# Handing eight rows of every third slot to SyncE instead of two whole slots in a graph kernel

## The chip, the cores and the metric

The kernel runs on one core of a Trainium2 chip. Its engines are named here as in the profile: PE (TensorE), DVE (VectorE), ACT (ScalarE), POOL (GpSimd) and SP (SyncE); SPq is SyncE's queue of DMA issues. The metric is the device time of one execution in microseconds (us). The median of three runs of the kernel before is 2762.7 us (2762.46 to 2763.45).

## The reference

Four layers of message passing over one graph of 6250 nodes and 100000 edges, 128 features each. The edges are sorted by their destination. Cut to what matters:

```python
h = relu(layernorm(x))
for l in range(2):                                   # layers 0 and 1: with edge attributes
    msg = relu(h[src] + edge_attr)                   # a row of 128 floats for each edge
    agg = segment_sum(msg, dst)
    z = (h + agg) @ W1[l] + b1[l]
    z = relu(batchnorm(z) * gamma[l] + beta[l])
    h = relu(z @ W2[l] + b2[l])
x = x + h
h = relu(layernorm(x))
for l in range(2):                                   # layers 2 and 3: without edge attributes
    agg = segment_sum(h[src], dst)
    z = relu(((1 + eps[l]) * h + agg) @ wA[l].T + bA[l]) @ wB[l].T + bB[l]
    h = relu(z) if l == 0 else z
out = x + h
```

## The kernel before

Layers 0 and 1 take the edges in 49 turns each. A turn is four slots (u = 0 to 3) of 512 edges, an edge's place being one of 128 partitions and one of four columns j. Turns are numbered through both layers, n = 0 to 97, and `n % TURNS` is the place in the layer. In each turn:

- GpSimd gathers the node rows `h[src]` from a table in device memory into `xg`, which has two buffers (n % 2). One indirect DMA fetches a column j of a slot, 128 rows of 512 bytes, so a slot costs four and a turn sixteen (line 605). Ahead of each half turn it waits until the slots of two turns earlier in the same buffer have been summed (line 602).
- SyncE loads the edge attributes three turns ahead into the ring `ea` (load_turn, lines 479 and 483), after a wait for the scatter of the turn whose place in the ring comes free (line 521).
- ScalarE copies a slot of attributes into a bank of PSUM (line 680). VectorE adds the gathered rows to it: this is slot_sum, line 1012, and it counts in the semaphore `summed`. ScalarE applies the relu (line 685).
- VectorE makes one-hot matrices of the destinations (line 971), TensorE scatters the messages with them (line 1376), VectorE adds the window to the accumulator (line 924).
- Beside this, VectorE (line 999) and TensorE (line 1360) count the pairs of source and destination for layers 2 and 3, in units. ScalarE evicts a finished unit (line 672) and SyncE stores it (line 518).

Layers 2 and 3 multiply these counts with the node features (line 1397) and gather only the edges that are left over.

Two slots of a layer are not gathered by GpSimd: slot 2 of turns 25 and 48. SyncE prefetches them row by row into a buffer of their own, `row_slot`, six partitions in each turn, from turns 2 and 26 on (gather_rows, line 487). For a partition it reads the four indices into registers (line 500) and issues four DMAs of one row of 512 bytes (line 504). The sum of such a slot reads `row_slot` and waits for all its 512 rows (line 1009). After layer 1 the same buffer serves as `product` in the counted layers.

Each engine runs its own program in the order it is written in, and semaphores alone tie them together. SyncE's loop over the turns of a layer is lines 514 to 523: stores of finished units, edge load, rows.

Of the kernel before, what the change touches and what calls it, by code (L numbers as in the profile page):

```python
# [16 lines left out]
P = 128  # L17
NODES = 6250
EDGES = 100000
D = 128  # L20
EPP = 4
SUP = P * EPP
# [3 lines left out]
SLOTS = 4  # L26
TURNS = SUPERS // SLOTS
HALVES = (range(0, 2), range(2, SLOTS))
# [7 lines left out]
GROUPS = -(-BLOCKS // GB)  # L36
# [9 lines left out]
CW = 40  # L46
# [33 lines left out]
UPG = 12  # L80
KEPT = (LEFT_PAIRS + 1) * UPG
RING = 3
CELL_RING = 6
EDGE_TURNS = 2 * TURNS
RAW_TURNS = 2
ROW_SLOT = 2
ROW_TURNS = (25, TURNS - 1)
ROW_STARTS = (2, 26)
ROW_STEP = 6
RAW_CHUNKS = SLOTS * EPP  # L90

LAYER_UNITS = [min(range(UNITS), key=lambda k: abs(2 * UNIT_END[k] - CHUNKS)) + 1, UNITS]
# [20 lines left out]
    return [UNIT_OF[c] for c in chunks if c + 1 in UNIT_END]  # L113


def by_rows(n, u):

    return u == ROW_SLOT and n % TURNS in ROW_TURNS


def landed(n, u):

    return sum(not by_rows(t, u) for t in range(n % 2, n + 1, 2))


def hots(n):
# [41 lines left out]
def gnn_kernel(nc, x, src, dst, edge_attr, W1, b1, gamma, beta, W2, b2,  # L168
               w1a, b1a, w1b, b1b, eps1, w2a, b2a, w2b, b2b, eps2, out):
    with ExitStack() as ctx:  # L170
        ctx.enter_context(nc.allow_non_contiguous_dma(reason="columns of biases"))

        def sb(name, shape, dt=F32):
            return ctx.enter_context(nc.sbuf_tensor(name, shape, dt))

        def sem(name):
            return ctx.enter_context(nc.semaphore(name))
# [4 lines left out]
        table = nc.dram_tensor("node_table", [PADDED, D], F32, kind="Internal").ap()  # L182
# [34 lines left out]
        src_all = sb("src_all", [P, SUPERS + SLOTS, EPP], I32)  # L217
# [37 lines left out]
        xg = sb("xg", [P, 2, SLOTS, EPP, D])  # L255
# [11 lines left out]
        cells = cell_room[:, 0:CELL_RING * CB].rearrange("p (r c) -> p r c", c=CB)  # L267
        counts = [cell_room[:, 0:UPG * HALF_B * CW].rearrange("p (s c) -> p s c", s=UPG),
                  hid[:, :].bitcast(F16)[:, 0:UPG * (BLOCKS - HALF_B) * CW].rearrange("p (s c) -> p s c", s=UPG)]
        row_slot = sb("row_slot", [P, EPP * D])  # L270
        product = row_slot[:, 0:UPG * CW].rearrange("p (s c) -> p s c", s=UPG)
        count_out = sb("count_out", [P, 2, CB], F16)

        xp_room = sb("xp_room", [P, BLOCKS * PARTS * D], BF16)
# [19 lines left out]
        ea_stage = psG[:, 3, 0:EPP * D]  # L294
# [36 lines left out]
        table_written = sem("table_written")  # L331
# [26 lines left out]
        raw_centred = sem("raw_centred")  # L358
        raw_step = sem("raw_step")
        gathered = [[sem(f"gathered{q}_{u}") for u in range(SLOTS)] for q in range(2)]  # L360
        row_landed = [sem(f"row_landed{k}") for k in range(len(ROW_TURNS))]
        ea_staged = sem("ea_staged")
        ea_loaded = [sem(f"ea_loaded{t}") for t in range(RING)]
        summed = sem("summed")
# [75 lines left out]
        def _(sp):  # L440
# [43 lines left out]
                             edge_attr[e1:e1 + SUP, :].rearrange("(p j) d -> p (j d)", j=EPP)  # L484
                             ).then_inc(ea_loaded[t], 16)

            def gather_rows(layer, t):

                for k, (first, used) in enumerate(zip(ROW_STARTS, ROW_TURNS)):
                    p0 = (t - first) * ROW_STEP  # L490
                    if not 0 <= p0 < P:
                        continue
                    if t == first:
                        sp.wait_ge(table_written, 16 * GROUPS * (layer + 1))
                        if layer or k:
                            last = (layer * TURNS + ROW_TURNS[k - 1] - (0 if k else TURNS)) * SLOTS + ROW_SLOT
                            sp.wait_ge(summed, last + 1)
                    s = used * SLOTS + ROW_SLOT
                    for p in range(p0, min(p0 + ROW_STEP, P)):
                        _, rows = nc.values_load_multi_w_load_instructions(  # L500
                            src_all[p:p + 1, s, :], [mybir.EngineType.SP], min_val=0, max_val=NODES - 1,
                            skip_runtime_bounds_check_because="the load checks its address against the table itself")
                        for j, row in enumerate(rows):
                            sp.dma_start(row_slot[p:p + 1, j * D:(j + 1) * D],
                                         table[bass.DynSlice(row, 1), :]).then_inc(row_landed[k], 16)

            def store_table(version):

# [5 lines left out]
            def edges(layer):  # L514
                for n in range(layer * TURNS, (layer + 1) * TURNS):
                    for k in units_in(turn_chunks(n)):
                        sp.wait_ge(count_evicted, k + 1)
                        sp.dma_start(count_store[k], count_out[:, k % 2, :]).then_inc(count_stored[k % 2], 16)
                    if n + RING < EDGE_TURNS:

                        sp.wait_ge(scattered[n % 2], sp.snap(rounds * (n // 2 + 1) + 1))
                        load_turn(n + RING)
                    gather_rows(layer, n % TURNS)

            def load_half(layer, k, h):

# [48 lines left out]
        @block.gpsimd  # L575
        def _(pool):
            nc.gpsimd.memset(rows_x[:, BLOCKS - 1, :], 0.0).then_inc(pad_cleared, 1)
            nc.gpsimd.memset(acc[:, PADDED:ACC], 0.0).then_inc(consts_made, 1)
            nc.gpsimd.memset(small_eps[:, :], LN_EPS).then_inc(consts_made, 1)
            nc.gpsimd.memset(ident[:, :], 0.0).then_inc(consts_made, 1)  # L580
            pool.wait_ge(consts_made, 3)
            nc.gpsimd.affine_select(out=ident[:, :], in_=ident[:, :], compare_op=ALU.not_equal, fill=1.0,
                                    base=0, pattern=[[-1, P]], channel_multiplier=1).then_inc(consts_made, 1)
            nc.gpsimd.iota(iota_c[:, :], pattern=[[1, IOTA]], base=0, channel_multiplier=0).then_inc(more_consts, 1)
            nc.gpsimd.iota(round_off[:, :], pattern=[[WIN, BLOCKS + 1]], base=0, channel_multiplier=0,
                           allow_small_or_imprecise_dtypes=True).then_inc(more_consts, 1)
            nc.gpsimd.memset(ones_row[:, :], 1.0).then_inc(more_consts, 1)
            pool.wait_ge(src_ready, 2)
            for layer in range(2):

                if layer == 1:
                    pool.wait_ge(table_written, 16 * GROUPS * 2)
                for n in range(layer * TURNS, (layer + 1) * TURNS):
                    if n == RAW_TURNS:
                        pool.wait_ge(table_written, 16 * GROUPS)
                    for u in range(SLOTS):
                        if by_rows(n, u):
                            continue
                        h = u // len(HALVES[0])
                        if n >= 2 and u == min(v for v in HALVES[h] if not by_rows(n, v)):  # L600

                            pool.wait_ge(summed, (n - 2) * SLOTS + HALVES[h][-1] + 1)
                        for j in range(EPP):
                            s = (n % TURNS) * SLOTS + u
                            nc.gpsimd.indirect_dma_start(  # L605
                                xg[:, n % 2, u, j, :], None, x if n < RAW_TURNS else table,
                                bass.IndirectOffsetOnAxis(ap=src_all[:, s, j:j + 1], axis=0),
                            ).then_inc(gathered[n % 2][u], 16)
            rounds = load_rounds(pool)
            skipped, pairs, use = load_plan(pool)  # L610
            for layer in range(2, LAYERS):

                pool.wait_ge(table_written, 16 * GROUPS * (layer + 1))

                def turn(k, q):

                    m = pool.snap(k + uses_before(layer, q, pairs))

                    pool.wait_ge(idx_ready[q], pool.snap(k + groups_before(layer, pairs) + 1))

                    pool.wait_ge(reduced[q], pool.snap(m * rounds + 1))
                    pool.sem_inc(slots_opened, 1)
                    for u in range(SLOTS):
                        for j in range(EPP):
                            nc.gpsimd.indirect_dma_start(  # L625
                                xg[:, q, u, j, :], None, table,
                                bass.IndirectOffsetOnAxis(ap=idx[:, q, u, j:j + 1], axis=0),
                            ).then_inc(row_gathered[q][u // len(HALVES[0])], 16)

                with pool.Fori(0, pairs) as k:  # L630
                    turn(k, 0)
                    turn(k, 1)
                turn(pairs, 0)
# [197 lines left out]
        def _(dve):  # L831
# [171 lines left out]
            def slot_sum(n, u):  # L1003

                dve.wait_ge(ea_staged, (n - RAW_TURNS) * SLOTS + u + 1)
                rows = xg[:, n % 2, u, :, :].rearrange("p j d -> p (j d)")
                if by_rows(n, u):
                    k, rows = ROW_TURNS.index(n % TURNS), row_slot[:, :]
                    dve.wait_ge(row_landed[k], 16 * SUP * (n // TURNS + 1))
                else:  # L1010
                    dve.wait_ge(gathered[n % 2][u], 16 * EPP * landed(n, u))
                nc.vector.tensor_tensor(ea[:, n % RING, u, :, :].rearrange("p j d -> p (j d)"), ea_stage, rows,  # L1012
                                        ALU.add).then_inc(summed, 1)

            def edges(layer):
# [556 lines left out]
```

## Time and profile before

| | |
|---|---|
| median of three runs | 2762.7 us |
| the profiled execution | 2765.04 us |
| its span in the trace | 2763.1 us |
| POOL busy | 1931.7 us (70%) |
| PE busy | 1918.2 us (69%) |
| DVE busy | 1713.2 us (62%) |
| ACT busy | 744.4 us (27%) |
| granted TensorE clock, mean share of full speed | 0.844 |
| layer 0, first to last gather | 13.3 to 986.4 us |
| layer 1, first to last gather | 1041.3 to 2010.1 us |
| layers 2 and 3 | from there to the end |

Register, branch, semaphore and DMA-issuing instructions are not counted as busy, so SyncE has no busy time of its own in the profile. What it does is read from the timeline of its queue, SPq, where each row gives the start, the time from the first to the end of the last of a run of instructions of a line, and their count. A gather on POOL is counted as busy while GpSimd works on the instruction, not while its data travel.

### The profile page before, as it was taken

How to read it: one execution, taken by the hardware profiler on the slowest of the kernel's cores; microseconds unless marked ns; L12 is line 12 of the kernel's file. 1: busy time of each engine (PE TensorE's matmuls, PEld its weight loads, DVE VectorE, ACT ScalarE, POOL GpSimd, SP SyncE). 2: the span in 40 equal slices, each digit the busy share in tenths (PEclk: the TensorE clock that was granted, in tenths of full speed). 3: DMA queues.
4: the chain of work that ended last, by engine and by line, in shares of the span. 5: the costliest groups of instructions: out<-in, count | busy, mean ns of one | idle time of the engine just before them, and what ended most of it. 6: DMA issues, size and time to landing. Idle time of an engine off the chain costs nothing.

```text
span 2763.1 us, 36979 instructions
## 1 busy us (share of the span) xinstructions
PE 1918.2 (69%) x9233; PEld 1284.2 (46%) x9233; DVE 1713.2 (62%) x2755; ACT 744.4 (27%) x1002; POOL 1931.7 (70%) x2044
## 2 busy tenths in 40 slices
PE   2566565666565672656566665666678999989999
PEld 2454353444344442444434443444444565545655
DVE  7887677777677753777677777777774222442223
ACT  4222222222223242233233333333361000220001
POOL 6777777777777726777777777777707777367773
PEclk8788777877778786887778888878878999999999
DMA  6343333434334433344444444545436665466653
GB/s 199 113 130 118 111 114 122 129 107 127 122 114 137 128 100 94 121 144 125 147 129 147 154 151 142 166 144 165 140 100 202 209 221 190 144 206 210 221 190 115
DMA packets 228497, 404.17 MB, mean 146 GB/s; under 512 B 43016, under 2 KB 132956, under 8 KB 228324
## 3 DMA queue, kind: packets, MB, share of 16 engines
q1 hardware_dynamic: 163300, 269.00, 28.1%
q0 software_dynamic: 65024, 133.30, 18.2%
q8 instruction: 56, 0.92, 0.1%
q14 instruction: 117, 0.96, 0.1%
HBM read 337.92 MB, written 64.21 MB: 146 GB/s over the span
## 4 chain that ended last, share of the span: by engine, by line
POOL 49%; PE 26%; issue 17%; DVE 3%; DMA 3%; ACT 1%; DVEq 1%; SPq 0%; POOLq 0%; ACTq 0%
POOL xg L605 49%; PE psA L1397 17%; PE psG L1412 4%; DMA xg<-node_table,src_all 2%; PE psG L1461 2%; PE psA L1469 1%; PE psG L1376 1%; PE psG L1491 0%; DVE xp_room L1012 0%; DVE acc L924 0%; DVE hid L1108 0%; PE psA L1478 0%; DVE xp_room L849 0%; DVEq L946 0%; DMA hid<-in_src_dram 0%
## 5 line engine op out<-in xcount | busy, mean ns | idle before, releaser
L605 POOL DMA_INDIRECT xg<-node_table,src_all x1520 | 1438.3, 946 | 518.1 <-issue 458.0
L1376 PE MATMUL psG<-hid,xp_room 128*128 128x160 f32 x3072 | 635.6, 385 | 464.7 <-DVE hid L971 453.5
L1376 PEld LDWEIGHTS psG<-hid,xp_room 128*128 128x128 f32 x3072 | 616.3, 262 | 513.2 <-issue 502.4
L1360 PE MATMUL psA<-cell_room,xp_room 128*128 128x512 f16 (+1 forms) x2176 | 531.7, 395 | 271.2 <-ACT count_out L672 214.5
L999 DVE TENSOR_SCALAR cell_room<-psG,cell_all 128x980 f16<-128x980 int16 x1088 | 712.0, 711 | 0.0
L625 POOL DMA_INDIRECT xg<-node_table,idx x480 | 460.2, 959 | 256.7 <-issue 252.9
L680 ACT COPY psG<-xp_room 128x512 f32<-128x512 f32 x384 | 226.4, 590 | 1260.8 <-DVE xp_room L1012 1241.9
L1012 DVE TENSOR_TENSOR xp_room<-psG,xg 128x512 f32<-128x512 f32 x380 | 259.0, 682 | 381.5 <-DMA xg<-node_table,src_all 375.6
L1360 PEld LDWEIGHTS psA<-cell_room,xp_room 128*128 128x128 f16 x2176 | 211.1, 102 | 551.5 <-ACT count_out L672 249.9
L924 DVE TENSOR_TENSOR acc<-acc,row_slot 128x40 f32 x192 | 39.2, 204 | 395.1 <-ACT row_slot L732 371.6
L971 DVE SCALAR_TENSOR_TENSOR hid<-loc_all,round_off,psG 128x2560 f32<-128x2560 f32 x96 | 274.7, 2861 | 0.0
L1397 PE MATMUL psA<-cell_room,xp_room 128*128 128x480 f16 x1200 | 248.9, 369 | 21.9 <-DVE xp_room L1114 21.9
L1397 PE MATMUL psA<-hid,xp_room 128*128 128x480 f16 x1152 | 235.9, 366 | 0.0
L685 ACT ACTIVATE xp_room<-xp_room 128x1024 f32<-128x1024 f32 x196 | 206.0, 1052 | 7.1 <-DVE xp_room L917 3.9
L924 DVE TENSOR_TENSOR acc<-acc,psG 128x160 f32 x272 | 87.2, 321 | 189.1 <-issue 144.5
L1397 PEld LDWEIGHTS psA<-cell_room,xp_room 128*128 128x128 bf16 x1200 | 118.1, 99 | 147.6 <-issue 26.6
L672 ACT CAST count_out<-psA 128x1960 f16<-128x1960 f32 x96 | 171.2, 1783 | 52.9 <-PE psA L1360 52.6
L1397 PEld LDWEIGHTS psA<-hid,xp_room 128*128 128x128 bf16 x1152 | 112.7, 98 | 118.2
L1412 PE MATMUL psG<-rows_h,xg 128*128 128x160 f32 x960 | 135.3, 299 | 0.0
L1412 PEld LDWEIGHTS psG<-rows_h,xg 128*128 128x128 f32 x960 | 133.7, 190 | 3.5
L732 ACT COPY row_slot<-psA 128x480 f32<-128x480 f32 x16 | 8.9, 559 | 420.1 <-PE psA L1397 420.1
L1067 DVE SCALAR_TENSOR_TENSOR rows_h<-loc_all,round_off,psG 128x2560 f32<-128x2560 int16 x30 | 86.3, 2878 | 0.0
(146 smaller groups left out, 791.7 us busy)
## 6 DMA issues: line engine op xcount, KB each, us to landing
xp_room<-in_edge_attr_dram SPq DMA_DIRECT2D x98, 768.0 KB
cell_room<-count_store SPq DMA_DIRECT2D x16, 3000.0 KB, 11.8
count_store<-count_out SPq DMA_DIRECT2D x96, 490.0 KB, 3.3
hid<-count_store SPq DMA_DIRECT2D x16, 2880.0 KB
row_slot<-node_table SPq DMA_DIRECT2D x2048, 0.5 KB
xp_room<-in_edge_attr_dram SPq DMA_DIRECT2D x98, 256.0 KB
xg<-node_table,src_all POOLq DMA_INDIRECT x1520
node_table<-rows_h SPq DMA_DIRECT2D x48, 256.0 KB
```

Of the source, the lines that this page charges most:

```text
L605: nc.gpsimd.indirect_dma_start(xg[:, n % 2, u, j, :], None, x if n < RAW_TURNS else table, bass.IndirectOffsetOnAxis(ap=src_all[:, s, j:j ...
L625: nc.gpsimd.indirect_dma_start(xg[:, q, u, j, :], None, table, bass.IndirectOffsetOnAxis(ap=idx[:, q, u, j:j + 1], axis=0),).then_inc(row_ ...
L672: act.copy(count_out[:, k % 2, :], psA[:, :, :].rearrange("p k c -> p (k c)")[:, 0:CB]).then_inc(count_evicted, 1)
L680: act.copy(ea_stage, ea[:, n % RING, u, :, :].rearrange("p j d -> p (j d)")).then_inc(ea_staged, 1)
L685: act.activation(half, half, ACT.Relu).then_inc(msg_ready, 1)
L971: nc.vector.scalar_tensor_tensor(out=rows.rearrange("p u j w -> p (u j) w"), in0=loc.unsqueeze(2).broadcast_to((P, SLOTS * EPP, WIN)), sca ...
L999: nc.vector.tensor_scalar(cells[:, c % CELL_RING, h * IOTA:(h + 1) * IOTA], iota_bank[:, 0:IOTA], float(h * IOTA), cell_all[:, c:c + 1], A ...
L1012: nc.vector.tensor_tensor(ea[:, n % RING, u, :, :].rearrange("p j d -> p (j d)"), ea_stage, rows, ALU.add).then_inc(summed, 1)
L1360: last = nc.tensor.matmul(psA[:, bank, 0:w], src_hot[:, hots(n) % 2, i, :], cells[:, c % CELL_RING, c0:c0 + w], start=(c == first), stop=( ...
L1376: last = nc.tensor.matmul(psG[:, q, h * WIN:(h + 1) * WIN], ea[:, t, u, j, :], rows[:, u, j, :], start=(u == slots[0] and j == 0), stop=(u ...
L1397: last = nc.tensor.matmul(out_cols, xp[:, b, part, :], counts[h][:, :, i * CW:(i + 1) * CW], start=(b == 0 and part == 0), stop=(b == BLOC ...
L1412: last = nc.tensor.matmul(psG[:, q, h * WIN:(h + 1) * WIN], xg[:, q, u, j, :], late_hot[:, q, u * EPP + j, :], start=(u == slots[0] and j ...
```

## The change

Slot 2 of every turn from the fifth of a layer on (ROW_FIRST = 4) is now shared. GpSimd's four gathers of that slot fetch the first 120 partitions, and SyncE fetches the last 8 row by row, into the same buffer `xg`. It issues them in iteration n of its loop for turn n + 2, after waiting for the sum of slot 2 of turn n, which read that part of the buffer before. The sum of the slot waits for both. Slot 2 of turns 25 and 48 is no longer prefetched whole; `row_slot` goes, and `product` becomes a tensor of its own. The number of row DMAs goes from 2048 (two layers, two slots, 512 rows) to 2880 (two layers, 45 turns, 32 rows).

```diff
-ROW_TURNS = (25, TURNS - 1)
-ROW_STARTS = (2, 26)
-ROW_STEP = 6
+ROW_PARTS = 8
+ROW_FIRST = 4
...
+def rows_of(n, u):
+
+    return ROW_PARTS if u == ROW_SLOT and n % TURNS >= ROW_FIRST else 0
...
-        row_slot = sb("row_slot", [P, EPP * D])
-        product = row_slot[:, 0:UPG * CW].rearrange("p (s c) -> p s c", s=UPG)
+        product = sb("product", [P, UPG, CW])
...
+            def gather_rows(layer, n):
+
+                if n >= (layer + 1) * TURNS or not rows_of(n, ROW_SLOT):
+                    return
+                if n == layer * TURNS + ROW_FIRST:
+                    sp.wait_ge(table_written, 16 * GROUPS * (layer + 1))
+                sp.wait_ge(summed, (n - 2) * SLOTS + ROW_SLOT + 1)
+                for p in range(P - ROW_PARTS, P):
+                    _, rows = nc.values_load_multi_w_load_instructions(
+                        src_all[p:p + 1, (n % TURNS) * SLOTS + ROW_SLOT, :], [mybir.EngineType.SP],
+                        min_val=0, max_val=NODES - 1,
+                        skip_runtime_bounds_check_because="the load checks its address against the table itself")
+                    for j, row in enumerate(rows):
+                        sp.dma_start(xg[p:p + 1, n % 2, ROW_SLOT, j, :],
+                                     table[bass.DynSlice(row, 1), :]).then_inc(row_landed[n % 2], 16)
...
-                    gather_rows(layer, n % TURNS)
+                    gather_rows(layer, n + 2)
...
                     for u in range(SLOTS):
-                        if by_rows(n, u):
-                            continue
                         h = u // len(HALVES[0])
-                        if n >= 2 and u == min(v for v in HALVES[h] if not by_rows(n, v)):
+                        if n >= 2 and u == HALVES[h][0]:
...
-                                xg[:, n % 2, u, j, :], None, x if n < RAW_TURNS else table,
-                                bass.IndirectOffsetOnAxis(ap=src_all[:, s, j:j + 1], axis=0),
+                                xg[0:P - rows_of(n, u), n % 2, u, j, :], None, x if n < RAW_TURNS else table,
+                                bass.IndirectOffsetOnAxis(ap=src_all[0:P - rows_of(n, u), s, j:j + 1], axis=0),
...
-                    dve.wait_ge(gathered[n % 2][u], 16 * EPP * landed(n, u))
+                dve.wait_ge(gathered[n % 2][u], 16 * EPP * (n // 2 + 1))
+                if rows_of(n, u):
+                    dve.wait_ge(row_landed[n % 2], 16 * EPP * ROW_PARTS * row_turns(n))
```

GpSimd's program from its last constant on to the end of the gathers of layers 0 and 1, before (a row is an instruction's line, what it is, the tensors, the shape, and how often it stands there in a row):

```order
L585 IOTA round_off 128x50
L587 MEMSET ones_row 1x128
L605 DMA xg<-in_x_dram,src_all 128x128 x32
L605 DMA xg<-node_table,src_all 128x128 x1520
L407 TENSOR_LOAD plan_i
L407 ISA x2
```

and now, up to the gathers of layer 0's seventh turn:

```order
L581 MEMSET ones_row 1x128
L597 DMA xg<-in_x_dram,src_all 128x128 x32
L597 DMA xg<-node_table,src_all 128x128 x40
L597 DMA xg<-node_table,src_all 120x128 x4
L597 DMA xg<-node_table,src_all 128x128 x12
L597 DMA xg<-node_table,src_all 120x128 x4
L597 DMA xg<-node_table,src_all 128x128 x12
L597 DMA xg<-node_table,src_all 120x128 x4
```

Of the 1520 gathers of 128 partitions in a row, groups of four are now of 120, with twelve of 128 between them, and 16 gathers have been added in all.

SyncE's program where one iteration of its loop ends and the next begins, in turns 2 and 3 of layer 0, before (ISA and TENSOR_LOAD set registers; what an instruction waits for is in brackets):

```order
L504 ISA
L504 DMA row_slot<-node_table 1x128
L479 DMA xp_room<-in_edge_attr_dram 128x3x512 [waits scattered1]
L483 DMA xp_room<-in_edge_attr_dram 128x512
L500 TENSOR_LOAD src_all
L504 ISA
L504 DMA row_slot<-node_table 1x128
```

and now:

```order
L498 ISA
L498 DMA xg<-node_table 1x128
L477 DMA xp_room<-in_edge_attr_dram 128x3x512 [waits scattered1]
L481 DMA xp_room<-in_edge_attr_dram 128x512
L493 TENSOR_LOAD src_all [waits summed]
L498 ISA
L498 DMA xg<-node_table 1x128
```

Between two edge loads the sequence of one index read and four row DMAs stood six times and now stands eight times, and the first read of an iteration waits for `summed`.

## Rows read from the trace of the kernel before

**Rows 1.** The page, costliest groups: count, busy us, mean ns, idle before, releaser.

```profile
L605 POOL DMA_INDIRECT xg<-node_table,src_all x1520 | 1438.3, 946 | 518.1 <-issue 458.0
```

**Rows 2.** The page, chain that ended last, share of the span by line.

```profile
POOL xg L605 49%; PE psA L1397 17%; PE psG L1412 4%; DMA xg<-node_table,src_all 2%; PE psG L1461 2%; PE psA L1469 1%; PE psG L1376 1%; PE psG L1491 0%; DVE xp_room L1012 0%; DVE acc L924 0%; DVE hid L1108 0%; PE psA L1478 0%; DVE xp_room L849 0%; DVEq L946 0%; DMA hid<-in_src_dram 0%
```

**Rows 3.** Idle time before line L1012 by what ended it: us, times.

```profile
  DMA xg<-node_table,src_all: 375.6, 191
```

**Rows 4.** Line L605, all of its gathers from the table: ns min/median/max.

```profile
L605 POOL DMA_INDIRECT xg<-node_table,src_all x1520: 940/944/3108, 54.2 to 2009.1; - x190
```

**Rows 5.** Timeline, turns 38 to 41: start us, us, instruction, count, idle before.

```profile
800.06 1.49 SPq L504 DMA_DIRECT2D row_slot<-node_table  x4
...
803.45 0.67 DVE L1012 TENSOR_TENSOR xp_room<-psG,xg 128x512 f32<-128x512 f32 x1
...
805.24 0.41 SPq L479 DMA_DIRECT2D xp_room<-in_edge_attr_dram  x1
...
805.68 0.48 SPq L483 DMA_DIRECT2D xp_room<-in_edge_attr_dram  x1
806.88 12.96 SPq L504 DMA_DIRECT2D row_slot<-node_table  x24
...
810.90 0.69 DVE L1012 TENSOR_TENSOR xp_room<-psG,xg 128x512 f32<-128x512 f32 x1 [4.24 <-DMA xg<-node_table,src_all]
...
811.92 0.94 POOL L605 DMA_INDIRECT xg<-node_table,src_all  x1 [0.30 <-DVE xp_room L1012]
...
827.10 0.41 SPq L479 DMA_DIRECT2D xp_room<-in_edge_attr_dram  x1
...
828.75 13.37 SPq L504 DMA_DIRECT2D row_slot<-node_table  x24
...
831.90 0.94 POOL L605 DMA_INDIRECT xg<-node_table,src_all  x1 [0.30 <-issue]
```

**Rows 6.** Timeline of SyncE's queue, turns 2 to 4.

```profile
114.42 0.37 SPq L479 DMA_DIRECT2D xp_room<-in_edge_attr_dram  x1
...
145.42 0.38 SPq L518 DMA_DIRECT2D count_store<-count_out  x1
145.93 0.41 SPq L479 DMA_DIRECT2D xp_room<-in_edge_attr_dram  x1
...
148.33 12.89 SPq L504 DMA_DIRECT2D row_slot<-node_table  x24
```

**Rows 7.** The page, queue of the gathers: packets, MB.

```profile
q0 software_dynamic: 65024, 133.30, 18.2%
```

**Rows 8.** Timeline, end of layer 0.

```profile
985.50 0.94 POOL L605 DMA_INDIRECT xg<-node_table,src_all  x1 [0.30 <-issue]
...
989.00 4.18 SPq L504 DMA_DIRECT2D row_slot<-node_table  x8
994.26 0.69 DVE L1012 TENSOR_TENSOR xp_room<-psG,row_slot 128x512 f32<-128x512 f32 x1 [9.24 <-DMA row_slot<-node_table]
...
995.61 0.69 DVE L1012 TENSOR_TENSOR xp_room<-psG,xg 128x512 f32<-128x512 f32 x1 [0.66 <-ACT psG L680]
```

**Rows 9.** Timeline, SyncE in turn 51, and the end of layer 1.

```profile
1114.93 0.37 SPq L479 DMA_DIRECT2D xp_room<-in_edge_attr_dram  x1
...
1985.60 0.89 SPq L518 DMA_DIRECT2D count_store<-count_out  x2
...
2009.13 0.94 POOL L605 DMA_INDIRECT xg<-node_table,src_all  x1 [0.31 <-issue]
...
2011.74 0.69 DVE L1012 TENSOR_TENSOR xp_room<-psG,xg 128x512 f32<-128x512 f32 x1 [2.43 <-DMA xg<-node_table,src_all]
```

**Rows 10.** Line L518 up to turn 46, and from turn 52 to 95.

```profile
L518 SPq DMA_DIRECT2D count_store<-count_out x24: 351/381/383, 145.4 to 961.8; - x24
...
L518 SPq DMA_DIRECT2D count_store<-count_out x69: 344/381/1202, 1129.5 to 1986.0; - x69
```

**Rows 11.** Timeline of GpSimd, first gather of layer 1.

```profile
1041.35 0.94 POOL L605 DMA_INDIRECT xg<-node_table,src_all  x1 [54.91 <-DMA node_table<-rows_h]
```

More of the change, by code:

```diff
@@ L113, in units_in, with row_turns @@
     return [UNIT_OF[c] for c in chunks if c + 1 in UNIT_END]
[L116 to L123, printed above, removed]
+def rows_of(n, u):
+    return ROW_PARTS if u == ROW_SLOT and n % TURNS >= ROW_FIRST else 0
+def row_turns(n):
+    return sum(rows_of(t, ROW_SLOT) > 0 for t in range(n % 2, n + 1, 2))
 def hots(n):
@@ L360, in gnn_kernel @@
         gathered = [[sem(f"gathered{q}_{u}") for u in range(SLOTS)] for q in range(2)]
-        row_landed = [sem(f"row_landed{k}") for k in range(len(ROW_TURNS))]
+        row_landed = [sem(f"row_landed{q}") for q in range(2)]
         ea_staged = sem("ea_staged")
@@ L485, in load_turn @@
                              ).then_inc(ea_loaded[t], 16)
[L487 to L491, printed above, removed]
-                        continue
[L493 to L505, printed above, removed]
+            def gather_rows(layer, n):
[12 more added lines that the diff above has]
+                                     table[bass.DynSlice(row, 1), :]).then_inc(row_landed[n % 2], 16)
             def store_table(version):
@@ L596, in _ @@
                     for u in range(SLOTS):
-                        if by_rows(n, u):
-                            continue
                         h = u // len(HALVES[0])
-                        if n >= 2 and u == min(v for v in HALVES[h] if not by_rows(n, v)):
+                        if n >= 2 and u == HALVES[h][0]:
                             pool.wait_ge(summed, (n - 2) * SLOTS + HALVES[h][-1] + 1)
@@ L1005, in slot_sum @@
                 dve.wait_ge(ea_staged, (n - RAW_TURNS) * SLOTS + u + 1)
[L1006 to L1010, printed above, removed]
-                    dve.wait_ge(gathered[n % 2][u], 16 * EPP * landed(n, u))
-                nc.vector.tensor_tensor(ea[:, n % RING, u, :, :].rearrange("p j d -> p (j d)"), ea_stage, rows,
+                dve.wait_ge(gathered[n % 2][u], 16 * EPP * (n // 2 + 1))
+                if rows_of(n, u):
+                    dve.wait_ge(row_landed[n % 2], 16 * EPP * ROW_PARTS * row_turns(n))
+                nc.vector.tensor_tensor(ea[:, n % RING, u, :, :].rearrange("p j d -> p (j d)"), ea_stage,
+                                        xg[:, n % 2, u, :, :].rearrange("p j d -> p (j d)"),
                                         ALU.add).then_inc(summed, 1)
```

## The prediction

> **What bounds the kernel now.** I read the page first. GpSimd's gathers of node rows (L605) are its largest group [rows 1], and the chain that ended last runs through them for half the span, the counted layers' matmuls (L1397) following with 17% [rows 2]. The wait list of VectorE's slot sums (L1012) says the same from the receiver's side: 375.6 us of waiting go to gathers that have not landed [rows 3]. GpSimd hardly waits for anybody: of the 518.1 us of idle time before these gathers 458.0 are issue [rows 1]. So in the two edge layers a gather costs its period on GpSimd: turn 40 starts its gathers at 811.92 and turn 41 at 831.90, so a turn of 16 takes 19.98 us and one gather 1.249 us, 0.944 of it work [rows 4, 5].
>
> The second thing to read is SyncE's own timeline, because the change gives it 40% more to do. An iteration of its loop stores finished count units (L518), waits for the scatter of that turn, issues the edge load (L479, L483), and then the rows. In the early turns it never waits: a burst, a store at 145.42, the next edge load at 145.93 [rows 6]. In mid layer it works from the load at 805.24 to the end of its rows at 819.84 (806.88 + 12.96), which is 14.60 us, and from 827.10 to 842.12, which is 15.02 us; then it waits for the next scatter [rows 5]. I take 14.81 us for an iteration with 24 rows and no store.
>
> **The change on GpSimd.** Both prefetched slots go back to it, so each layer has 784 gathers where it had 776: 8 x 1.249 = 10.0 us more. In return 180 gathers of each layer (45 turns of four) fetch 120 partitions, not 128. No row shows a gather of another height, so their saving s is bounded. If the 944 ns were all proportional to the rows, s is 8/128 of it, 59 ns, and a layer gets back 10.6 us; if it goes with something other than the rows, s is 0; a dearer form cannot be excluded, and the nearest row is the longest gather, 3108 ns [rows 4]. I take s = 0, since the one height there is has one duration (940 to 944 ns, minimum to median).
>
> The queue row bears on this: 133.30 MB in 65024 packets [rows 7] are 2050 bytes a packet, four rows of 512, so a gather of 128 rows is 32 packets. The Trainium skill (DMA: Bandwidth & Descriptors, "Why a DMA increments its semaphore by 16 and not by 1") says that a transfer is spread over the largest number of engines up to 16 that divides its slowest dimension: 16 for 128 partitions, 15 for 120. Either way an engine gets eight rows, so by that rule nothing need become shorter for eight rows less, and GpSimd's part of the sum would be +10.0 us a layer. By strict proportion it would be -0.6. The 32 packets agree with 16 engines; nothing here shows the 15.
>
> GpSimd alone would therefore move the end of a layer as follows. Layer 0: its last gather ended at 986.44, but the last sum came at 995.61, held by SyncE's rows for 9.24 us [rows 8]. With 10.0 us more the gathers end at 996.4 and the sum 1.7 us later (as at 2010.07 to 2011.74 [rows 9]), 998.1: only 2.5 us later, since that old wait goes. Layer 1 had no such wait and ends 10.0 us later. GpSimd's floor is 12.5 us, less 360 s.
>
> **The change on SyncE.** It now issues 32 rows in an iteration. Four rows of one partition take 1.49 us and 24 take 12.96 or 13.37 [rows 5], so a partition more costs (12.96 - 1.49)/5 = 2.29 or 2.38 us. I take 2.33, two of them 4.7, and an iteration is 14.81 + 4.7 = 19.5 us. A count store adds 0.51 us (145.42 to 145.93 [rows 6]) or, in pairs, 0.89 for two [rows 9]. That stands against 19.98 us of GpSimd: the engine that had 5 us to spare in a turn now has none. And it starts late. The rows of turn 4 are issued in iteration 2, whose edge load starts at 114.42 [rows 6]; then come 45 iterations without a pause up to the rows of turn 48:
>
> Layer 0: 114.42 + 45 x 19.5 + 24 stores [rows 10] x 0.5 + 1.1 = 1005.0 us for the sum of turn 48's slot 2. The 1.1 is from the last row's issue (993.18) to the sum that waited for it (994.26) [rows 8]. Before, that sum stood at 994.26, so the layer ends 10.7 us later. It is later than GpSimd's 998.1, so SyncE decides.
>
> Layer 1: the rows of turn 53 begin behind the edge load of 1114.93 [rows 9]. 1114.93 + 45 x 19.5 - 0.9 (the last iteration has no edge load, 0.41 + 0.48 [rows 5]) + 69 stores [rows 10] x 0.45 + 1.1 = 2023.7, and the sum of slot 3 follows 1.35 us later, as at 994.26 to 995.61 [rows 8]: 2025.0, against 2011.74 [rows 9]. That is 13.3 us more, again past GpSimd's 10.0. There are nearly three times as many stores in this layer, which is why it loses more.
>
> Three covers hold this up. Does SyncE's wait for the scatter come on top? Turn 39 sums its slot 2 at 810.90, and the edge load that waits for its scatter starts at 827.10, 16.2 us later [rows 5]. In the new order SyncE comes to that wait two iterations less the way from edge load to sum (1.6 + 17.8 + 1.1) after that sum, 39.0 - 20.5 = 18.5 us, so it is met by about 2 us; without that cover the loop would stretch by the difference. Queued behind the waiting VectorE are the rest of its turn and, through it, TensorE and ScalarE; they follow at SyncE's pace. GpSimd is not held: the gathers of turn 41 (831.90) reuse a buffer whose slot 1 was summed at 803.45 [rows 5], 28 us earlier. VectorE's lag is largest early, about 19 us: turn 10's rows land near 114.42 + 7 x 19.5 + 1.0 + 1.1 = 253, its slot-2 gathers near 811.92 - 30 x 19.98 + 5.0 (turn 25 is a slot short) + 15.0 + 1.7 = 234.
>
> The tail behind each layer is unchanged: GpSimd's next gather waits 54.91 us for the table [rows 11], and all of it moves with the last sum. The separate buffer for products changes no order. The sum is 10.7 + 13.3 = +24.0 us. The profiled execution took 2765.04 us (span 2763.1, 1.9 around it), which makes 2789.0; the median of the three runs is 2.3 below it, so 2786.7, say 2787 us.
>
> **The rivals.**
> SyncE's burst is cheaper than I read (the 14.60 iteration and 2.29 hold throughout: 19.2 us), so it keeps pace and GpSimd alone decides: layer 0 would have SyncE at 991.5, below the floor. At s = 0 that gives +12.5 us, 2775. For it: one of the two mid-layer iterations. Against it: the other one, and layer 1's stores.
> Faster than before: the gather's time is proportional to its rows, s = 59 ns, and SyncE keeps pace too. Then 12.5 - 21.2 = -8.7 us, 2754. It decides from s = 35 ns on, and only if an iteration in layer 0 stays below 19.26 us, where SyncE's sum would come no later than before. It speaks against it that both have to hold.
> SyncE dearer: the early iteration from 145.93 took long, its rows starting 2.40 us after the load (148.33) where 1.64 is usual [rows 6, 5]. If more of them do, or the second load's read waits, 0.25 us more in 90 iterations is +22 us: 2809.
> The 120-partition form is dearer on GpSimd. From 46 ns each in layer 0 (8.3 us over 180) and 18 in layer 1 it overtakes SyncE; with 0.30 us more, one more issue gap, 180 x 0.30 = 54 us a layer on the floor give 12.5 + 108 = +120, 2883.
>
> **How the numbers follow.** Forecast 0.72, with its own range 2777 to 2800 (0.12 us an iteration either way is 11 us); SyncE cheap, GpSimd's floor 0.09 (with part of s this falls inside no change); faster 0.05; SyncE dearer 0.10; dear gather 0.04. A difference of 0.2%, 5.5 us, is about what a measurement of this kernel can tell from none. Faster has the 0.05; same 0.07, the floor with an s of about 20 to 50 ns; slower 0.88. The range leaves out the faster case, the dear gather and the far part of the dear SyncE: 2768 to 2809.
>
> **What would show it.** VectorE's wait for SyncE's rows, one wait of 9.24 us before [rows 8], should become the largest wait of the slot sums, a few us in nearly every turn of layer 0 from turn 4 on, and the wait for gathers should shrink. SyncE's timeline should be solid from 114 us to the end of layer 0, iterations 19.5 us without a store, 32 rows in about 17.8. The first gather of layer 1, at 1041.35 [rows 11], should come near 1052. If instead the slot sums still wait on gathers and SyncE pauses before its edge loads, GpSimd was the bound and the step that failed is SyncE's pace; a median below 2763 would need that and a duration near 885 ns for the 120-row gathers.

## The result, and the profile after

The changed kernel takes 2861.06 us (median of 8 runs, 2854.88 to 2864.51) against 2763.51 us of the kernel before beside it: 1.035 times the time, 95% interval 1.0339 to 1.0361. That is 97.6 us slower. The forecast was slower by 24 us, with a range of 2768 to 2809 us: the sign was right and the size was not.

The profiled execution took 2860.51 us, with a span of 2858.5 us. From its page: the chain that ended last, by engine and by line; the group of GpSimd's gathers (count, busy us, mean ns, idle before); and the queue of the gathers.

```profile
SPq 44%; PE 25%; issue 15%; POOL 7%; DVE 5%; DMA 3%; ACT 1%; DVEq 0%; ACTq 0%
SPq L498 27%; PE psA L1387 17%; SPq L493 13%; POOL xg L597 7%; PE psG L1402 4%; SPq L481 2%; PE psG L1451 2%; DMA xg<-node_table 1%; SPq L477 1%; PE psA L1459 1%; DVE xp_room L1001 1%; SPq L512 1%; DMA xg<-node_table,src_all 1%; PE psG L1366 1%; PE psG L1481 0%
...
L597 POOL DMA_INDIRECT xg<-node_table,src_all x1536 | 1466.5, 955 | 554.3 <-issue 461.9
...
q0 software_dynamic: 65536, 132.89, 17.3%
```

Before, GpSimd's gathers made up 49% of the chain [rows 2]; now they have 7%, and SyncE's queue has 44%: its row DMAs (L498), its reads of indices (L493), its edge loads (L477, L481). GpSimd's own gathers take 9 ns more in the mean (946 [rows 1], now 955). The waits of VectorE's slot sums (us, times, longest) say who is waited for:

```profile
DVE xp_room L1001 <- DMA xg<-node_table: 481.4, 83, 7.9
...
DVE xp_room L1001 <- DMA xg<-node_table,src_all: 84.0, 26, 6.9
```

The first row is the waits for SyncE's rows, 83 of up to 7.9 us, where there was one of 9.24 us [rows 8]; the second is GpSimd's gathers, which had 375.6 us [rows 3]. SyncE's timeline (start us, us, count) shows its loop in early layer 0 and in late layer 1:

```profile
174.36 0.42 SPq L477 DMA_DIRECT2D xp_room<-in_edge_attr_dram  x1
174.82 0.48 SPq L481 DMA_DIRECT2D xp_room<-in_edge_attr_dram  x1
176.01 17.87 SPq L498 DMA_DIRECT2D xg<-node_table  x32
194.02 0.42 SPq L477 DMA_DIRECT2D xp_room<-in_edge_attr_dram  x1
194.48 0.49 SPq L481 DMA_DIRECT2D xp_room<-in_edge_attr_dram  x1
195.68 17.91 SPq L498 DMA_DIRECT2D xg<-node_table  x32
...
1933.18 17.49 SPq L498 DMA_DIRECT2D xg<-node_table  x32
1950.73 0.86 SPq L512 DMA_DIRECT2D count_store<-count_out  x2
1951.63 0.82 SPq L477 DMA_DIRECT2D xp_room<-in_edge_attr_dram  x1
1952.49 1.28 SPq L481 DMA_DIRECT2D xp_room<-in_edge_attr_dram  x1
1954.99 17.76 SPq L498 DMA_DIRECT2D xg<-node_table  x32
1972.81 0.86 SPq L512 DMA_DIRECT2D count_store<-count_out  x2
```

Without a store an iteration takes 19.66 us (174.36 to 194.02), and the way from the end of one burst to the first row of the next is 1.80 us (193.88 to 195.68). With two stores the iteration is 22.08 us (1950.73 to 1972.81) and that way 4.3 us (1950.67 to 1954.99): the stores themselves take 0.86 of it, but the edge load behind them takes 0.82 and 1.28 us for its two pieces in place of 0.42 and 0.48, and from its end to the first row, where the indices are read, it is 1.22 us in place of 0.71. Where each layer ends:

```profile
1021.12 0.69 DVE L1001 TENSOR_TENSOR xp_room<-psG,xg 128x512 f32<-128x512 f32 x1 [7.13 <-DMA xg<-node_table]
...
1022.47 0.69 DVE L1001 TENSOR_TENSOR xp_room<-psG,xg 128x512 f32<-128x512 f32 x1 [0.66 <-ACT psG L672]
...
1068.36 0.94 POOL L597 DMA_INDIRECT xg<-node_table,src_all  x1 [64.22 <-DMA node_table<-rows_h]
...
2106.09 0.69 DVE L1001 TENSOR_TENSOR xp_room<-psG,xg 128x512 f32<-128x512 f32 x1 [0.65 <-ACT psG L672]
```

Layer 0's last sum moved from 995.61 [rows 8] to 1022.47, 26.9 us. From the first gather of layer 1 to its last sum it was 970.4 us (1041.35 [rows 11] to 2011.74 [rows 9]) and is 1037.7 us now, 67.3 more. Together these are 94.2 of the 95.4 us by which the span grew, so 1.2 us are left for the tails and the counted layers. The first gather of layer 1, which was to come near 1052, came at 1068.36.

### The profile page after: what moved, and what is told of

Read it like the earlier page. It is cut to its first block, busy times and chain, and to the rows that moved or that the text cites. A ratio compares the mean times of both kernels' runs of the same rounds, so it can differ in the third digit from the quotient of the medians.

```text
span 2858.5 us, 39698 instructions
## 1 busy us (share of the span) xinstructions
PE 1925.7 (67%) x9233; PEld 1231.1 (43%) x9233; DVE 1699.9 (59%) x2755; ACT 746.0 (26%) x1002; POOL 1963.5 (69%) x2060
## 4 chain that ended last, share of the span: by engine, by line
SPq 44%; PE 25%; issue 15%; POOL 7%; DVE 5%; DMA 3%; ACT 1%; DVEq 0%; ACTq 0%
SPq L498 27%; PE psA L1387 17%; SPq L493 13%; POOL xg L597 7%; PE psG L1402 4%; SPq L481 2%; PE psG L1451 2%; DMA xg<-node_table 1%; SPq L477 1%; PE psA L1459 1%; DVE xp_room L1001 1%; SPq L512 1%; DMA xg<-node_table,src_all 1%; PE psG L1366 1%; PE psG L1481 0%
## 5 line engine op out<-in xcount | busy, mean ns | idle before, releaser
L597 POOL DMA_INDIRECT xg<-node_table,src_all x1536 | 1466.5, 955 | 554.3 <-issue 461.9
L1350 PE MATMUL psA<-cell_room,xp_room 128*128 128x512 f16 (+1 forms) x2176 | 619.8, 443 | 594.7 <-ACT count_out L664 369.7
L1366 PE MATMUL psG<-hid,xp_room 128*128 128x160 f32 x3072 | 556.2, 351 | 226.0 <-DVE hid L963 223.2
L1366 PEld LDWEIGHTS psG<-hid,xp_room 128*128 128x128 f32 x3072 | 542.6, 234 | 275.8 <-issue 271.5
L1350 PEld LDWEIGHTS psA<-cell_room,xp_room 128*128 128x128 f16 x2176 | 228.8, 111 | 933.7 <-ACT count_out L664 406.2
L916 DVE TENSOR_TENSOR acc<-acc,product 128x40 f32 x192 | 38.9, 203 | 395.6 <-ACT product L724 346.9
L677 ACT ACTIVATE xp_room<-xp_room 128x1024 f32<-128x1024 f32 x196 | 206.1, 1052 | 5.5 <-DVE xp_room L909 4.0
L724 ACT COPY product<-psA 128x480 f32<-128x480 f32 x16 | 8.9, 559 | 420.5 <-PE psA L1387 420.5
```

What stands on the lines that cost most here:

```text
L597: nc.gpsimd.indirect_dma_start(xg[0:P - rows_of(n, u), n % 2, u, j, :], None, x if n < RAW_TURNS else table, bass.IndirectOffsetOnAxis(ap= ...
L1350: last = nc.tensor.matmul(psA[:, bank, 0:w], src_hot[:, hots(n) % 2, i, :], cells[:, c % CELL_RING, c0:c0 + w], start=(c == first), stop=( ...
L1366: last = nc.tensor.matmul(psG[:, q, h * WIN:(h + 1) * WIN], ea[:, t, u, j, :], rows[:, u, j, :], start=(u == slots[0] and j == 0), stop=(u ...
```

## The experiments

My theory behind the result (A): SyncE's loop decides, and its extra time over the forecast is what the large transfers issued right behind a count store take. The rivals: a store costs SyncE its time whatever stands behind it, or by its data (B), or the gathers of 120 partitions decide (C).

**GpSimd's half alone.** No rows from SyncE, and no wait for them:

```diff
-                    gather_rows(layer, n + 2)
...
-                if rows_of(n, u):
-                    dve.wait_ge(row_landed[n % 2], 16 * EPP * ROW_PARTS * row_turns(n))
```

> GpSimd's half of the change alone: it gathers 120 partitions in slot 2 of every turn from the fifth on and no whole slots are prefetched; SyncE fetches no rows, so the last eight partitions of these slots hold older rows. Theory A (SyncE's rows decide in the changed kernel): without them the layers run at GpSimd's pace, 16 more gathers and four of 980 ns in each turn: layer 0 ends 9 us later than before, layer 1 17 us, 2785 to 2793. Theory C (the gathers of 120 partitions, or what they do to the sums, decide): 2845 to 2865 as with the rows.

Measured: 2792.99 us, 1.0109 times before (1.0092 to 1.0126). The chain by line is GpSimd's again:

```profile
POOL xg L596 49%; PE psA L1384 17%; PE psG L1399 4%; DMA xg<-node_table,src_all 4%; PE psG L1448 2%; PE psA L1456 1%; DVE xp_room L998 1%; PE psG L1478 0%; DVE hid L1095 0%; PE psA L1465 0%; DVE xp_room L840 0%; DVE acc L915 0%; PE psG L1363 0%; DMA hid<-in_src_dram 0%; DVE xp_room L1101 0%
```

So this half costs 29.9 us, and no more: theory C falls.

**SyncE's half alone.** GpSimd gathers all 128 partitions; SyncE's rows go to a spare buffer, and the sum waits for them:

```diff
-        product = sb("product", [P, UPG, CW])
+        row_spare = [sb("row_spare", [P, EPP * D]), sb("product_room", [P, EPP * D])]
+        product = row_spare[1][:, 0:UPG * CW].rearrange("p (s c) -> p s c", s=UPG)
...
-                        sp.dma_start(xg[p:p + 1, n % 2, ROW_SLOT, j, :],
+                        sp.dma_start(row_spare[n % 2][p:p + 1, j * D:(j + 1) * D],
...
-                                xg[0:P - rows_of(n, u), n % 2, u, j, :], None, x if n < RAW_TURNS else table,
-                                bass.IndirectOffsetOnAxis(ap=src_all[0:P - rows_of(n, u), s, j:j + 1], axis=0),
+                                xg[:, n % 2, u, j, :], None, x if n < RAW_TURNS else table,
+                                bass.IndirectOffsetOnAxis(ap=src_all[:, s, j:j + 1], axis=0),
```

> SyncE's half of the change alone: GpSimd gathers all 128 partitions of every slot; SyncE fetches the same 32 rows in a turn, but into a spare buffer that nobody reads, and the sum of the slot still waits for them. Theory A (SyncE decides): GpSimd's turn of 19.98 us instead of 20.15 changes nothing, 2850 to 2865. Theory C (the 120-partition gathers decide): SyncE's rows are hidden and the 16 more gathers alone are paid, 2775 to 2785.

Measured: 2856.48 us, 1.0335 times before (1.0318 to 1.0353), within 5 us of the whole change. The sums wait for the rows in their two spare buffers, as in the changed kernel:

```profile
DVE xp_room L1002 <- DMA row_spare<-node_table: 257.5, 43, 7.8
DVE xp_room L1002 <- DMA product_room<-node_table: 231.9, 43, 7.2
```

The two halves cost 29.9 and 93.4 us alone, and 97.6 together. So they do not add up: they lie beside each other, and the longer one decides.

**The stores issued by ScalarE.** SyncE's loop without its stores:

```diff
-                    for k in units_in(turn_chunks(n)):
-                        sp.wait_ge(count_evicted, k + 1)
-                        sp.dma_start(count_store[k], count_out[:, k % 2, :]).then_inc(count_stored[k % 2], 16)
...
                             ).then_inc(count_evicted, 1)
+                    act.wait_ge(count_evicted, k + 1)
+                    act.dma_start(count_store[k], count_out[:, k % 2, :]).then_inc(count_stored[k % 2], 16)
```

> ScalarE issues the count stores right behind its eviction; SyncE issues none; nothing else of the changed kernel moves. Theory A (the cost lies in SyncE's own issue of large transfers one behind the other): SyncE's iteration is 19.55 us flat, below the 20.15 of GpSimd's turn, so both layers end on GpSimd: 2785 to 2795. Theory B (the edge load is slow because the stores' data fill the DMA engines, whoever issues them): the second edge load and the first read stay long (1.3 and 1.0 us in turns with two stores), only the 0.43 us of the issue itself go: 93 x 0.43 = 40 us, 2820.

Measured: 2795.8 us, 1.0119 times before (1.0102 to 1.0135), a microsecond above the range of theory A and 24 below B. SyncE's timeline late in layer 1, where the same data are stored in the same turns:

```profile
1940.65 0.41 SPq L477 DMA_DIRECT2D xp_room<-in_edge_attr_dram  x1
1941.11 0.48 SPq L481 DMA_DIRECT2D xp_room<-in_edge_attr_dram  x1
1942.30 18.41 SPq L498 DMA_DIRECT2D xg<-node_table  x32
1960.85 0.41 SPq L477 DMA_DIRECT2D xp_room<-in_edge_attr_dram  x1
```

The edge load is back at 0.41 and 0.48 us, and the iteration is 20.20 us. So 65 of the 97.6 us went with the stores' place in SyncE's queue. Layer 1 takes 987.8 us from its first gather to its last sum, and 987.7 with GpSimd's half alone. SyncE's iteration there, 20.16 us in the mean, has become as long as GpSimd's turn (20.15), and not 19.55 as theory A had it: a burst of 32 rows takes 17.98 us in the mean in layer 0 and 18.40 in layer 1, where the changed kernel has 17.81 and 17.82. It is longer where there are more stores, 69 in layer 1 against 24; why is open.

**The stores in mid burst.** The stores go behind the first four partitions of the rows (gather_rows takes the partitions as an argument):

```diff
...
-                    for k in units_in(turn_chunks(n)):
-                        sp.wait_ge(count_evicted, k + 1)
-                        sp.dma_start(count_store[k], count_out[:, k % 2, :]).then_inc(count_stored[k % 2], 16)
...
-                    gather_rows(layer, n + 2)
+                    gather_rows(layer, n + 2, range(P - ROW_PARTS, P - ROW_PARTS // 2))
+                    for k in units_in(turn_chunks(n)):
+                        sp.wait_ge(count_evicted, k + 1)
+                        sp.dma_start(count_store[k], count_out[:, k % 2, :]).then_inc(count_stored[k % 2], 16)
+                    gather_rows(layer, n + 2, range(P - ROW_PARTS // 2, P))
```

> The count stores of an iteration are moved from ahead of its edge load to between the two halves of its row burst. Theory A (in the changed kernel SyncE's loop decides, and a store costs some 1.2 us there because the edge load and the first index read behind it take longer): an iteration falls to 19.55 us plus 0.5 for each store; layer 0 ends some 14 us earlier, layer 1 goes down to GpSimd's pace, 50 to 65 us shorter; 2790 to 2800. Theory B (a store costs SyncE that much wherever it stands, or SyncE is slow for another reason, such as reading its longer program): no change, 2850 to 2865. Theory C (GpSimd's gathers decide): no change either.

Measured: 2912.02 us, 1.0541 times before (1.0523 to 1.0558). No theory had that total. The last sum of layer 0, SyncE's timeline late in layer 1, and then the waits of ScalarE for the stores and of TensorE for ScalarE:

```profile
1011.04 0.69 DVE L1002 TENSOR_TENSOR xp_room<-psG,xg 128x512 f32<-128x512 f32 x1 [6.17 <-DMA xg<-node_table,src_all]
...
1916.57 0.42 SPq L477 DMA_DIRECT2D xp_room<-in_edge_attr_dram  x1
1917.03 0.49 SPq L481 DMA_DIRECT2D xp_room<-in_edge_attr_dram  x1
1918.23 8.40 SPq L498 DMA_DIRECT2D xg<-node_table  x16
1926.69 0.85 SPq L517 DMA_DIRECT2D count_store<-count_out  x2
1928.97 8.78 SPq L498 DMA_DIRECT2D xg<-node_table  x16
1940.77 0.41 SPq L477 DMA_DIRECT2D xp_room<-in_edge_attr_dram  x1
...
ACT count_out L665 <- DMA count_store<-count_out: 345.5, 35, 18.1
...
PE psA L1351 <- ACT count_out L665: 467.7, 71, 15.1
```

Layer 0, where an iteration has one store at most, went as theory A had it: its last sum comes at 1011.04 in place of 1022.47, 11.4 us earlier (14 forecast), and an iteration with a store takes 19.93 us in the mean where the changed kernel takes 20.60. With rows behind it, one store costs 0.37 us over the 19.56 without, no more than its own issue. All of the loss is in layer 1, which takes 1101.7 us from its first gather to its last sum in place of 1037.7.

There, too, the edge load is 0.42 and 0.49 us. But SyncE now stands still from 1937.75 to 1940.77, in wait for a scatter. I had moved the stores some ten us later in the loop, and `count_out` has two places: ScalarE could not evict, TensorE could not count, and the scatter that TensorE does behind it came late. In the changed kernel ScalarE waited 55.3 us in 23 waits for a store, TensorE 369.7 us in 72 for ScalarE, and SyncE 145.4 us in 13 for a scatter; here it is 345.5 in 35, 467.7 in 71, and 241.9 in 39. A wait took the place of the one removed, and it was longer. That reading rests on the waits; no run took it apart.

**Only the small piece of the edge load behind the stores.** The stores keep their place; the large piece (768 KB) goes into mid burst, and the small one (256 KB) stays behind the stores (load_turn takes the pieces as an argument):

```diff
...
-                        load_turn(n + RING)
-                    gather_rows(layer, n + 2)
+                        load_turn(n + RING, (1,))
+                    gather_rows(layer, n + 2, range(P - ROW_PARTS, P - ROW_PARTS // 2))
+                    if n + RING < EDGE_TURNS:
+                        load_turn(n + RING, (0,))
+                    gather_rows(layer, n + 2, range(P - ROW_PARTS // 2, P))
```

> The count stores stay at the head of SyncE's iteration. Of the edge load only the small piece (256 KB) follows them; the large one (768 KB) is issued between the fourth and the fifth partition of the row burst. Theory A (large transfers issued one right behind the other hold SyncE's next instructions): from the end of one burst to the first row of the next falls from 4.30 us (mean of the 23 iterations with two stores in the changed kernel) to about 2.5, from 2.73 with one store to about 2.2, the large piece takes 0.4, and the total falls by 25 to 50 us, 2810 to 2835. Theory B (a store costs SyncE that much whatever stands behind it): the first read takes what the loads took, 2850 to 2865.

Measured: 2834.21 us, 1.0256 times before (1.0239 to 1.0274), 27 us less than the changed kernel.

```profile
1884.49 0.86 SPq L514 DMA_DIRECT2D count_store<-count_out  x2
1885.40 0.57 SPq L483 DMA_DIRECT2D xp_room<-in_edge_attr_dram  x1
1887.11 8.36 SPq L500 DMA_DIRECT2D xg<-node_table  x16
1895.52 0.41 SPq L478 DMA_DIRECT2D xp_room<-in_edge_attr_dram  x1
```

The large piece is 0.41 us where it follows rows. Over the iterations with two stores the way from burst to first row fell from a mean of 4.3 to 3.0 us, not to the 2.5 expected, and with one store from 2.7 to 2.4, not to 2.2: the index read behind the small piece takes 1.08 us in the mean behind two stores and 1.27 behind one, where it takes 0.49 without a store. Part of that way only moved into mid burst with the large piece. Counted over whole iterations, from last row to last row, those with two stores fell from 22.14 to 21.16 us, those without from 19.59 to 19.34, and those with one stayed, 20.58 and 20.61. So theory A holds for a part of what a pair costs, about 1 us of 2.5. Behind a single store the read took what the loads had taken, as theory B has it for this order. But where rows follow the stores, in the run with the stores in mid burst, their index read takes 0.49 us in the mean behind one store and 1.15 behind two. So one store alone leaves nothing behind, and a second store or the small piece behind it is enough to make what follows slow; whether it goes with bytes or with the number of transfers was not tried.

**Rows of layer 0 from turn 14 on.**

```diff
+def first_row(n):
+
+    return ROW_FIRST if n >= TURNS else 14
...
-    return ROW_PARTS if u == ROW_SLOT and n % TURNS >= ROW_FIRST else 0
+    return ROW_PARTS if u == ROW_SLOT and n % TURNS >= first_row(n) else 0
...
-                if n == layer * TURNS + ROW_FIRST:
+                if n == layer * TURNS + first_row(n):
```

> In layer 0 SyncE's rows (and the 120-partition gathers) begin with turn 14 in place of turn 4, when VectorE has caught up with GpSimd; layer 1 as in the changed kernel. If the early start is what SyncE carries through layer 0 (its first burst can begin only at 114 us, and its iterations are too long to make that up): layer 0 ends near 1003 us instead of 1022, 2836 to 2848. If SyncE's pace alone decides and the start is nothing: 2855 to 2862.

Measured: 2843.3 us, 1.0296 times before (1.028 to 1.0311). The last sum of layer 0 stands at 1006.08 in place of 1022.47, 16.4 us earlier (some 19 expected):

```profile
1004.73 0.69 DVE L1006 TENSOR_TENSOR xp_room<-psG,xg 128x512 f32<-128x512 f32 x1 [7.46 <-DMA xg<-node_table]
...
1006.08 0.69 DVE L1006 TENSOR_TENSOR xp_room<-psG,xg 128x512 f32<-128x512 f32 x1 [0.66 <-ACT psG L677]
```

So SyncE had carried its late start at 114 us through the whole layer, as the prediction's sum had it.

**What a gather costs by its height.**

```diff
+HEIGHTS = (128, 127, 126, 124, 120, 112, 96, 64, 32)
...
+    t = n % TURNS
+    return HEIGHTS[(t - 4) // 5] if u == ROW_SLOT and t >= 4 else P
...
-                    gather_rows(layer, n + 2)
...
-                                xg[0:P - rows_of(n, u), n % 2, u, j, :], None, x if n < RAW_TURNS else table,
+                                xg[0:height(n, u), n % 2, u, j, :], None, x if n < RAW_TURNS else table,
...
```

> GpSimd's gathers of slot 2 fetch 128, 127, 126, 124, 120, 112, 96, 64 and 32 partitions in groups of five turns each from the fifth turn of a layer on; SyncE fetches no rows, so the other partitions of the slot hold older rows. What one gather takes, by its height. If the time is proportional to the rows: 944 ns at 128, 885 at 120, 708 at 96, 236 at 32. If it is the same whatever the height: 940 to 985 throughout. If it goes with the number of engines that share the rows evenly (16 for 128, 112, 96, 64 and 32, 15 for 120, 14 for 126, 4 for 124, 1 for 127): dear at 127 and 124, near 980 at 120 and 126, and falling with the rows at 112, 96, 64, 32.

One run, 2855.84 us. The timeline shows gathers of 127, 126, 124, 112 and 32 partitions, in this order:

```profile
208.52 2.56 POOL L605 DMA_INDIRECT xg<-node_table,src_all  x1 [0.30 <-issue]
...
340.61 0.98 POOL L605 DMA_INDIRECT xg<-node_table,src_all  x1 [0.30 <-issue]
...
441.44 1.30 POOL L605 DMA_INDIRECT xg<-node_table,src_all  x1 [0.30 <-issue]
...
649.14 0.93 POOL L605 DMA_INDIRECT xg<-node_table,src_all  x1 [0.30 <-issue]
...
949.66 0.86 POOL L605 DMA_INDIRECT xg<-node_table,src_all  x1 [0.30 <-issue]
```

The means over 40 gathers each, in ns:

| partitions | 128 | 127 | 126 | 124 | 120 | 112 | 96 | 64 | 32 |
|---|---|---|---|---|---|---|---|---|---|
| one gather | 945 | 2546 | 984 | 1288 | 982 | 928 | 914 | 903 | 866 |

96 rows less save 79 ns: a gather's time is nearly all its own, and its rows are nearly free. And 120 partitions cost 37 ns more than 128. The order is that of the rule that the prediction drew on. The Trainium skill (DMA: Bandwidth & Descriptors, "Why a DMA increments its semaphore by 16 and not by 1") would put 127 partitions on one engine, 124 on four, 126 on fourteen, 120 on fifteen and the others on sixteen. By that rule the dear gathers are those on fewer engines, and the one on a single engine is the dearest.

The sizes of the queue's packets in the traces agree with that. A gather of 128 partitions is 16 packets of 4096 bytes, eight rows each, and 16 of 4 bytes. A gather of 120 is 15 of 4096 bytes, one of 32 and 16 of 4: the changed kernel's queue has 360 packets of 32 bytes, as many as it has gathers of 120. In this run, by the packets of its turns, a gather of 124 has beside its rows 36 packets of 32 bytes and 12 of 28, which is four for each of 12 engines, and one of 127 has 225 and 15, which is sixteen for each of 15 engines. So a gather of 127 makes 272 packets where one of 128 makes 32, and the run's queue counts 77696 where the changed kernel's counts 65536. Which engine took which packet is not in the traces.

**A version that beats both.** In the kernel before, the first whole slot is taken from turn 24, so that the second is begun a turn earlier:

```diff
-ROW_TURNS = (25, TURNS - 1)
-ROW_STARTS = (2, 26)
+ROW_TURNS = (24, TURNS - 1)
+ROW_STARTS = (2, 25)
```

> The kernel before with the first prefetched slot in turn 24 instead of 25, so that the rows of turn 48 are begun one turn earlier and are all there when turn 48 comes to them. If the wait of 9.24 us at the end of layer 0 is on the path: the last sum goes from 995.6 to about 988, 2755 to 2757. If another wait takes its place (the scatter of turn 47 at 987, the count units): 2760 to 2763.

Measured: 2753.76 us, 0.9966 times before (0.9954 to 0.9978). The sums of slots 2 and 3 at the end of layer 0:

```profile
984.32 0.69 DVE L1012 TENSOR_TENSOR xp_room<-psG,row_slot 128x512 f32<-128x512 f32 x1 [0.66 <-ACT psG L680]
...
986.57 0.69 DVE L1012 TENSOR_TENSOR xp_room<-psG,xg 128x512 f32<-128x512 f32 x1 [1.55 <-DMA xg<-node_table,src_all]
```

The wait of 9.24 us [rows 8] is gone, the layer ends 9.0 us earlier, and the kernel gains 9.8.

## Why the prediction was right in its direction and wrong in its size

- **SyncE becomes the bound: right.** The chain, the waits of the sums and the two halves agree. GpSimd's floor was to be 12.5 us less 360 s; its half alone cost 29.9. With s = -37 ns in place of 0 the floor is 25.8; the remaining 4 us were not taken apart.
- **The saving s: the value taken, 0, was nearer than proportion, and still on the wrong side.** Gathers of 120 partitions take 0.98 us in the changed kernel too, in the mean of its 360. It does not show in the total, since SyncE is later. The 2050 bytes a packet that the prediction read from [rows 7] are no packet's size but the mean of 4096 and 4, and the 32 packets could not tell 16 engines from 15, since a gather of 120 makes 32 as well.
- **An iteration without a store, 19.5 us: right.** It is 19.59 in the mean of 20, and 32 rows take 17.81 for 17.8.
- **The start at 114.42 and no pause behind it: right.** SyncE starts that edge load at 114.33. The run with rows from turn 14 shows it from the other side.
- **The price of a count store: this step failed.** The prediction put it at 0.5 us alone and 0.89 for a pair, from [rows 6] and [rows 9], and summed 24 x 0.5 and 69 x 0.45. In the changed kernel the way from burst to first row is 1.80 us without a store, 2.73 with one (mean of the 38 iterations that do not wait for the scatter) and 4.3 with two (23 iterations): 0.93 and 2.5 us. Counted over whole iterations, the means are 20.6 us with one store and 22.14 with two, where the sum had 20.0 and 20.4. In layer 0, 24 iterations with one store x 0.6 and 20 without x 0.09 make 16.2 us: 1005.0 becomes 1021.2 where 1021.12 was measured. In layer 1 there are 24 iterations with two stores and an edge load behind them, x 1.74, 19 with one, x 0.6, and the last with two and no load, 0.6 over its term: 53.8 us, and 13.3 becomes 67.1 where 67.3 was measured. That closes the sum.
- **Why it failed.** I priced the stores by their own issue. In the kernel before, the edge load came after a pause for the scatter nearly always (827.10, some 7 us behind the burst that ended at 819.84 [rows 5]), so the time that a store leaves to the next large transfer lay in that pause. Late in layer 1 of that kernel an edge load 4.8 us behind two stores takes 0.40 and 0.49 us, and the first row comes 0.71 us later, as without a store:

```profile
1965.37 0.85 SPq L518 DMA_DIRECT2D count_store<-count_out  x2
1971.00 0.40 SPq L479 DMA_DIRECT2D xp_room<-in_edge_attr_dram  x1
1971.44 0.49 SPq L483 DMA_DIRECT2D xp_room<-in_edge_attr_dram  x1
1972.64 12.90 SPq L504 DMA_DIRECT2D row_slot<-node_table  x24
```

The change took the pause away. The one place where nothing lay between stood in [rows 6]: a store at 145.42, the edge load at 145.93, the first row only at 148.33, 2.40 us after the load. I saw it, but gave it 0.25 us in every iteration, 22 us in all, and a chance of 0.10 as a rival, instead of seeing that it was the iteration with a store. The Trainium skill (Perfetto Trace Analysis, "DMA Instruction — HWDGE (DVE, Sync)") says that the profiled interval of such an issue includes the wait for the shared descriptor generator. The 1.28 us of an issue that takes 0.48 otherwise agrees with that, and the trace does not show which part is wait.
- **The cover by the scatter, 2 us: it held in the changed kernel.** SyncE waits for a scatter about 5 us in all between the bursts of the two layers. It broke in the run with the stores in mid burst, where the scatter itself came late.
- **GpSimd is not held: wrong late in layer 1.** VectorE fell so far behind that GpSimd waited for it, 28.2 us in 20 waits by its list of waits (us, times, longest), 25.7 of them in twelve turns from 1824 us on. SyncE was later still, so it did not decide.

```profile
POOL xg L597 <- DVE xp_room L1001: 28.2, 20, 2.7
```

## What to carry to other kernels

Price work that is handed to a helper engine by the helper's whole loop, and with the order in which its instructions will stand once its pauses are gone: a pause in the trace can hide what the instruction before it leaves behind. Here a gather on GpSimd costs its instruction, not its rows (945 ns for 128, 866 for 32), so relief comes from whole gathers, while a row costs SyncE 0.56 us with its share of the index read (17.87 over 32). Before more is moved, look whether the existing arrangement waits somewhere: one turn's shift of a prefetch gave 9.8 us.

## What was not expected of the hardware

- Two stores of 490 KB in a row lengthen SyncE's next issues: an edge load's second piece took 1.28 us in place of 0.48, and from its end to the first row it was 1.22 us in place of 0.71.
- A gather of 127 partitions took 2546 ns and one of 124 took 1288, against 945 for 128.
- A gather of 127 partitions made 272 packets in the queue, 240 of them of 32 or 28 bytes, where one of 128 made 32.
- With the stores issued by ScalarE, SyncE's burst of 32 rows was longer in layer 1, 18.40 us in the mean for 17.82, while the edge loads became short.
